# Two norms in whole passes behind a convolution, or by lots of two batches inside it

**Profiler page.** One profiled execution on the slowest core, in us unless ns is written; L12 is line 12 of the kernel. 1 busy time (PEld: TensorE's weight loads), 2 busy tenths in 40 slices (PEclk: granted clock), 3 DMA queues, 4 the chain that ended last, 5 costly groups with the idle time before them and its releaser, 6 DMA issues.

```text
span 1419.9 us, 15893 instructions
## 1 busy us (share of the span) xinstructions
PE 1162.0 (82%) x4825; PEld 692.0 (49%) x4825; DVE 928.3 (65%) x2037; ACT 457.7 (32%) x872; POOL 482.5 (34%) x445
## 2 busy tenths in 40 slices
PE   3899999922856674999999989999998996499990
PEld 1444444411435543555555645555565664277770
DVE  5788888866669787667676667666764665332324
ACT  3544445335423365121221322112132322233330
POOL 4778888952235231400000000000000566155551
PEclk9999999975978898899999999999999997699995
DMA  4311112100000014000019000000000112434415
GB/s 138 111 58 58 57 58 76 39 0 1 0 1 0 1 38 170 9 23 16 21 65 377 15 8 23 15 22 22 1 16 15 44 54 67 123 102 118 114 43 187
DMA packets 60190, 81.86 MB, mean 58 GB/s; under 512 B 8620, under 2 KB 34623, under 8 KB 59617
## 3 DMA queue, kind: packets, MB, share of 16 engines
q1 hardware_dynamic: 55201, 72.54, 16.2%
q0 software_dynamic: 4672, 8.55, 1.9%
q10 hardware_dynamic: 256, 0.03, 0.0%
HBM read 33.77 MB, written 31.99 MB: 46 GB/s over the span
## 4 chain that ended last, share of the span: by engine, by line
PE 63%; DVE 19%; issue 7%; ACT 4%; POOL 4%; DMA 1%; SPq 1%; POOLq 0%; DVEq 0%; ACTq 0%
PE banks L1554 44%; PE banks L1429 7%; PE banks L1589 2%; PE banks L1361 2%; PE banks L1362 2%; DVE X L1917 1%; PE banks L1370 1%; DVE arena L688 1%; POOL arena L954 1%; DVE arena L1837 1%; DVE q_small L655 1%; ACT XN L1161 1%; POOL arena L961 1%; DVE arena L1868 1%; DVE arena L2018 1%
## 5 line engine op out<-in xcount | busy, mean ns | idle before, releaser
L1554 PE MATMUL banks<-arena 128*128 128x128 f32 (+4 forms) x1480 | 386.6, 399 | 6.6 <-DVE arena L2103 3.1
L1554 PEld LDWEIGHTS banks<-arena 128*128 128x128 f32 (+1 forms) x1480 | 203.9, 190 | 87.8 <-issue 59.8
L1429 PE MATMUL banks<-arena,ident 128*128 128x512 f32 x368 | 175.1, 608 | 10.4 <-DVE arena L1868 9.4
L1025 POOL IOTA arena<- 128x32 f32 x1 | 0.2, 204 | 485.8 <-DVE ttt_val_w L2110 485.8
L2045 DVE TENSOR_TENSOR arena<-banks,arena 128x512 f32<-128x512 f32 x64 | 44.2, 691 | 132.4 <-ACT arena L1253 132.4
L954 POOL TENSOR_TENSOR arena<-arena 128x512 f32<-128x512 f32 x96 | 112.2, 1194 | 17.1 <-ACT arena L1098 17.1
L1057 POOL DMA_INDIRECT expert_out_scratch<-arena x80 | 80.8, 1010 | 96.9 <-DVE arena L2305 75.8
L1429 PEld LDWEIGHTS banks<-arena,ident 128*128 128x128 f32 x368 | 67.7, 194 | 88.0 <-issue 64.9
L1868 DVE TENSOR_TENSOR arena<-arena,banks 128x512 f32<-128x512 f32 x152 | 96.1, 675 | 0.5 <-PE banks L1429 0.5
L1256 ACT ACTIVATE arena<-banks 128x512 f32<-128x512 f32 x64 | 38.2, 597 | 146.3 <-PE banks L1589 146.3
L1554 PEld LDWEIGHTS banks<-ttt_proj_w,arena 128*128 128x128 f32 x512 | 68.1, 195 | 32.2 <-ACT arena L1256 30.2
(11 more groups left out here) (319 smaller groups left out, 2106.6 us busy)
## 6 DMA issues: line engine op xcount, KB each, us to landing
arena<-arena SPq DMA_DIRECT2D x64, 224.0 KB
arena<-expert_in_scratch SPq DMA_DIRECT2D x16, 580.5 KB
expert_in_scratch<-arena SPq DMA_DIRECT2D x4, 1225.5 KB
expert_in_scratch<-arena SPq DMA_DIRECT2D x5, 967.5 KB
arena<-kT_scratch SPq DMA_DIRECT2D x16, 256.0 KB, 2.7
arena<-k_scratch SPq DMA_DIRECT2D x16, 256.0 KB, 2.7
arena<-in_L_ffn_W_dram SPq DMA_DIRECT2D x16, 256.0 KB, 3.0
arena<-expert_out_scratch SPq DMA_DIRECT2D x8, 512.0 KB, 7.3
```

Source lines behind the costliest of these rows:

```text
L1429: m = nc.tensor.matmul(bank[ACC[b % 2]][:], ident[:], src, start=first, stop=last)
L1554: return nc.tensor.matmul(out_, lhsT, rhs, start=start, stop=stop)
```

**Starting point.**

| | us |
|---|---|
| median of three runs | 1417.37 (1416.18 to 1418.85) |
| the profiled execution | 1421.92 |
| its span in the trace | 1419.9 |
| TensorE (matmul) busy | 1162.0, 82% |
| VectorE busy | 928.3, 65% |
| GpSimd busy | 482.5, 34% |
| ScalarE busy | 457.7, 32% |
| last residual of the convolution added | at 296.77 |
| first transposes of the feed-forward | at 343.98 |

**Reference program.**

```python
x = x + _L0_attn_ref(_layernorm(x), W_pe, b_pe, stt_energy, W_fc, gamma, beta)
x = x + _L0_ffn_ref(_layernorm(x), w_gate, w_up, w_down)
...
def _L0_attn_ref(x, ...):          # a convolution of 31 taps with weights per token
    ...
    for kk in range(K):
        out = out + w[:, :, kk:kk + 1] * padded[:, kk:kk + l, :]
    v = conv_loc @ W_fc.T + residual
    mu, var = mean(v), var(v)                     # over the 128 of one token
    return (v - mu) / sqrt(var + EPS) * gamma + beta

def _L0_ffn_ref(x, ...):           # every operand rounded to 4-bit levels in blocks of 16
    gate, y = fp4_linear(x, w_gate), fp4_linear(x, w_up)
    return fp4_linear(silu(gate) * y, w_down)
```

**Modification.** Group norm, first sum and second norm are cut into lots of two batches (the second norm: of four) and put into the convolution's orders from the third batch on: `ga` makes a lot's variance on VectorE, GpSimd takes its root (`pow`), `gb` makes scale and shift, `gn` lets ScalarE apply both in one pass, GpSimd multiplies by gamma, `gx` adds two batches to `X` and takes their statistics; `la` and `lb` do the same as `ga` and `gb` for the second norm of batches 0 to 3. Batches 6 and 7 follow behind the convolution, woven into the first feed-forward groups. ScalarE's square roots go there. The feed-forward's buffers for the first product move to space that the convolution doesn't use at its end, and the weights are turned in the last batch.

```diff
-DVE_ORDER = "t scan t t scale t t t pr0 t t t t pr1 res mx0 t pr2 t t t mx1 t pr3 t t mx2 t mx3 t quant sum".split()
-ACT_ORDER = "w1 rows sig0 cvT en0 w2 sig1 en1 sig2 en2 sig3 en3 exp0 exp1 exp2 exp3 w0 xn".split()
+DVE_ORDER = "t scan t t scale gb t t t pr0 t t t t pr1 res mx0 ga t pr2 t t t mx1 gx t pr3 la t t mx2 t mx3 lb t quant sum".split()
+ACT_ORDER = "w1 rows sig0 cvT en0 w2 sig1 en1 sig2 en2 sig3 en3 exp0 exp1 exp2 exp3 w0 xn gn".split()
...
+LOTS = [(0, 8), (8, 16), (16, 24), (0, 16), (24, 32), (16, 32)]
+GN_LOTS, LN2_LOTS = (0, 1, 2, 4), (3, 5)
...
 # GpSimd, in and behind batch b of the convolution
+                    if b == NB - 1 and u == 1:
+                        times_gamma(4)
+                        times_gamma(5)
+                    if b == NB - 1 and u == 2:
+                        lot_root(pool, 3)
                 x_beta(b)
-            for b in range(NB):
-                pool.wait_ge(centred.sem, centred.at((b + 1) * TPB))
-                pool.tensor_tensor(out=XN[:, b * TPB:(b + 1) * TPB, :], ... op=ALU.mult)
+                if b in (2, 4, 6):
+                    lot_root(pool, b // 2 - 1)
+                if b in (4, 6):
+                    times_gamma(b - 4)
+                    times_gamma(b - 3)
...
             round_divide(pool, 0)
+            lot_root(pool, 4)
+            round_divide(pool, 1)
+            scaled_back(0)
+            times_gamma(6)
+            times_gamma(7)
...
+            round_divide(pool, 2)
+            scaled_back(1)
+            lot_root(pool, 5)
 # ScalarE
+                    elif kind == "gn" and b in (3, 5, 7):
+                        group_normalised((b - 3) // 2)
+                    elif what == "sig0":
+                        weights_turned()              # in the last batch
+            normalised2(0)
+            normalised2(1)
             conv_turned(NB - 1)
...
             round_small(act, 0)
+            group_normalised(3)
+            normalised2(2)
             round_small(act, 1)
+            normalised2(3)
 # VectorE
+            def first_sum(b):
+                dve.wait_ge(xbeta_ready.sem, xbeta_ready.at(b + 1))
+                dve.wait_ge(gamma_applied.sem, gamma_applied.at(b + 1))
+                nc.vector.tensor_tensor(XB[:, b, :], XNB[:, b, :], XB[:, b, :], ALU.add).then_inc(x1_ready.sem, x1_ready.unit)
+                dve.wait_ge(x1_ready.sem, x1_ready.at(b + 1))
+                for n in range(b * TPB, (b + 1) * TPB):
+                    nc.vector.bn_stats(stats[:, n, :], X[:, n, :]).then_inc(ln["stats"].sem, ln["stats"].unit)
...
+                    elif kind == "ga" and b in (2, 4, 6):
+                        lot_ve(dve, b // 2 - 1, n_stats[0])
+                    elif kind == "gb" and b in (3, 5, 7):
+                        lot_rstd(dve, (b - 3) // 2)
+                    elif kind == "gx" and b in (5, 7):
+                        first_sum(b - 5)
+                        first_sum(b - 4)
+                    elif kind == "la" and b == 7:
+                        lot_ve(dve, 3, n_stats[0])
+                    elif kind == "lb" and b == 7:
+                        lot_rstd(dve, 3)
+            first_sum(4)
+            first_sum(5)
+            block_maxima(dve, 0)
+            block_maxima(dve, 1)
             scaled(NB - 1)
             residual(NB - 1)
+            lot_ve(dve, 4, n_stats[0])
+            level_bits(dve, 0)
+            level_add(dve, 0)
+            level_less(dve, 0)
+            lot_rstd(dve, 4)
...
             for k in range(1, NB):
...
+                if k == 1:
+                    first_sum(6)
+                    first_sum(7)
+                    lot_ve(dve, 5, n_stats[0])
+                elif k == 2:
+                    lot_rstd(dve, 5)
 # TensorE, in the last batch, where the others make the next batch's first gates
+                    elif what == "G0":
+                        turn_weights()
```

More of the change, by code:

```diff
@@ L223, in build @@
         xbeta_ready = signal("xbeta_ready")
-        centred = e_exp.again(NB * NG)
+        centred = counts_made.again(1)
         gamma_applied = signal("gamma_applied")
@@ L234, in build @@
         o4 = NT * FI
+        xq = view(o4, 2, L)
+        xqT = view(o4 + 2 * L, 2, L)
+        silu = view(o4 + 4 * L, 2, FI)
+        o4 += 4 * L + 2 * FI
         hq = view(o4, 2, TPB, FP)
@@ L238, in build @@
         o4 += 2 * FP
[L239 to L243, removed]
+        o8 = max(o, o4 + 5 * QN)
+        x_tmp = [view(o8 + i * L, L) for i in range(6)]
+        h_tmp = [view(o4 + i * QN, QN) if i < 5 else view(o8 + 6 * L, QN) for i in range(6)]
+        assert o8 + 6 * L + QN <= 30000
         WNc = sb("WNc", P, 3 * FC, P)
-        q_tmp = view(o4, 6, QN)
-        assert o4 + 6 * QN <= 30000
         q_small = sb("q_small", P, 8, QN // 16)
@@ L442, in build @@
               "mm": fc.again(NB), "logits": res_ready.again(NB), "shifted": logits_shifted,
-              "exp": e_exp.again(NB * NG + NT), "step": fp4_step.again(9 + 4 * 2 * NB), "prefix_mm": wqT_mm.again(2),
+              "exp": e_exp.again(NB * NG), "step": fp4_step.again(9 + 4 * 2 * NB), "prefix_mm": wqT_mm.again(2),
               "choice": level_step.again(3 * 2 * NB), "place": nrm_step.again(7 * NB), "scale": unit_ready.again(NB),
-              "index": wq_ready.again(5), "ve": ln["ve"].again(5), "inv": ln["std"].again(5),
+              "index": wq_ready.again(5), "ve": ln["ve"].again(9), "inv": ln["std"].again(9),
               "xn": ln["out"].again(3 * NT), "put": q_scaled, "counted": q_ready}
@@ L504, in layernorm_stats @@
                 nc.vector.bn_stats(stats[:, n, :], src[:, n, :]).then_inc(ln["stats"].sem, ln["stats"].unit)
+        ROOT_OF = {0: 1, 1: 2, 4: 9}
+        STEPS_BEFORE = {0: 0, 1: 11, 4: 22 + 6 * 10}
+        LOTS = [(0, 8), (8, 16), (16, 24), (0, 16), (24, 32), (16, 32)]
+        GN_LOTS, LN2_LOTS = (0, 1, 2, 4), (3, 5)
+        assert NT == 32 and NB == 8
         def layernorm_ve(dve, r, eps, n0=0, n1=NT):
-            dve.wait_ge(ln["stats"].sem, ln["stats"].at(n1 if r < 2 else r * NT))
+            dve.wait_ge(ln["stats"].sem, ln["stats"].at(n1 if r < 2 else 4 * NT))
+            base = STEPS_BEFORE[r]
             mean_e, m2_e, mean_o, m2_o = (stats[:, n0:n1, f] for f in (1, 2, 4, 5))
@@ L511, in layernorm_ve @@
             v = nc.vector
-            each = 11
             v.tensor_tensor(t0, mean_e, mean_o, ALU.add).then_inc(ln["step"].sem, ln["step"].unit)
-            dve.wait_ge(ln["step"].sem, ln["step"].at(r * each + 1))
+            dve.wait_ge(ln["step"].sem, ln["step"].at(base + 1))
             v.tensor_tensor(t1, mean_e, mean_o, ALU.subtract).then_inc(ln["step"].sem, ln["step"].unit)
-            dve.wait_ge(ln["step"].sem, ln["step"].at(r * each + 2))
+            dve.wait_ge(ln["step"].sem, ln["step"].at(base + 2))
             v.tensor_tensor(t2, m2_e, m2_o, ALU.add).then_inc(ln["step"].sem, ln["step"].unit)
-            dve.wait_ge(ln["step"].sem, ln["step"].at(r * each + 3))
+            dve.wait_ge(ln["step"].sem, ln["step"].at(base + 3))
             v.scalar_tensor_tensor(t3, t1, 0.25, t1, ALU.mult, ALU.mult).then_inc(ln["step"].sem, ln["step"].unit)
-            dve.wait_ge(ln["step"].sem, ln["step"].at(r * each + 4))
+            dve.wait_ge(ln["step"].sem, ln["step"].at(base + 4))
             v.tensor_scalar(mu, t0, 0.5, None, ALU.mult).then_inc(ln["step"].sem, ln["step"].unit)
-            dve.wait_ge(ln["step"].sem, ln["step"].at(r * each + 5))
-            if r == 2:
-                v.tensor_scalar(shift[:], mean[:], -1.0, None, ALU.mult).then_inc(shift_ready.sem, shift_ready.unit)
+            dve.wait_ge(ln["step"].sem, ln["step"].at(base + 5))
             v.scalar_tensor_tensor(t1, t2, 1.0 / D, t3, ALU.mult, ALU.add).then_inc(ln["step"].sem, ln["step"].unit)
-            dve.wait_ge(ln["step"].sem, ln["step"].at(r * each + 6))
+            dve.wait_ge(ln["step"].sem, ln["step"].at(base + 6))
             v.tensor_scalar(v_e, t1, eps, None, ALU.add).then_inc(ln["ve"].sem, ln["ve"].unit)
@@ L532, in layernorm_inv @@
             v = nc.vector
-            each = 11
-            dve.wait_ge(ln["std"].sem, ln["std"].at(r + 1))
+            base = STEPS_BEFORE[r]
+            dve.wait_ge(ln["std"].sem, ln["std"].at(ROOT_OF[r]))
             v.reciprocal(t0, root).then_inc(ln["step"].sem, ln["step"].unit)
-            dve.wait_ge(ln["step"].sem, ln["step"].at(r * each + 7))
+            dve.wait_ge(ln["step"].sem, ln["step"].at(base + 7))
             v.tensor_tensor(t1, t0, t0, ALU.mult).then_inc(ln["step"].sem, ln["step"].unit)
-            dve.wait_ge(ln["step"].sem, ln["step"].at(r * each + 8))
+            dve.wait_ge(ln["step"].sem, ln["step"].at(base + 8))
@@ L539, in layernorm_inv @@
             v.tensor_tensor(t2, t1, v_e, ALU.mult).then_inc(ln["step"].sem, ln["step"].unit)
-            dve.wait_ge(ln["step"].sem, ln["step"].at(r * each + 9))
+            dve.wait_ge(ln["step"].sem, ln["step"].at(base + 9))
```

(126 more changed lines are left out.)

**Predicted.** No single engine but a chain from the convolution's last residual to the feed-forward's fourth group was the limit: 342.5 us in place of 351.50, 9 us less, perhaps 1 us more from TensorE, giving 1407 us, range 1396 to 1416.

**After the run.** New time over old: 1.0091, so slower.

The kernel became slower: median 1433.27 us (1430.82 to 1434.54, 9 runs) against 1420.02 us before (10 runs); ratio 1.0091, 95% interval 1.0078 to 1.0104. The profiled execution took 1430.58 us, its span is 1428.1 us against 1419.9 before. The medians lie 13.3 us apart, the two profiled executions 8.7: that of before took longer than its median (1421.92 against 1420.02), that of after less (1430.58 against 1433.27), at a mean granted TensorE clock of 0.921 and 0.928. The traces therefore account for about 8 us of the loss; no trace shows where the other 5 arise.

The account below looks back on a forecast made before the run.

Parts of the forecast that it names:

- the norm work behind the convolution shrinks: Behind the last residual only a short chain for batches 6 and 7 is left, woven into the first three feed-forward groups.
- the last residual comes about 14 us later: End of the convolution: added norm work moves the last residual from 296.77 us some 14 us later, to about 311.
- bad case: In the convolution VectorE and GpSimd hold each other up by 25 us instead of 14: about 1419 us; slower, chance 0.07.
- four large operations that took 1.26 us each: In the norm, VectorE operations on two SBUF operands go at a busy GpSimd's pace: 5.05 us for four.
- the products by gamma (5.2 us): GpSimd, which ends the last batch, gets four more products by gamma ahead of that end, 1.3 us each.
- four first sums: VectorE gets four first sums inside or right behind the last batch, about 0.70 + 0.89 = 1.6 us each.
- GpSimd's products and roots are part of the price: Ahead of the last batch's end GpSimd gets four products by gamma, 5.2 us, and small roots without a figure.
- 351.50 us was the fourth group: Feed-forward before the change: the fourth group's levels, first at the steady pace, are cut at 351.50 us, 54.7 after the residual.
- The estimate of 342.5 us for the fourth group: Feed-forward after the change: the fourth group's levels come at 342.5 us in place of 351.50, so 9 us less.
- nothing changes from the fourth group on: Feed-forward from the fourth group's levels on: no change, so the 9 us gained there stay.
- The order of the last batch: In the last batch VectorE gets small steps of several lots and two block maxima ahead of the last scaling; no separate size.

**Why the prediction was wrong.**

The main cause of the loss: **the small norm steps that the change puts between VectorE's taps read and write SBUF alone, and beside a busy GpSimd they wait for its operations.** The steps are those of a lot (two or four batches normed together): variance, scale and shift, on 8 or 16 columns. One lot's variance took 4.21 us inside the convolution and 0.93 us behind it, with the same seven operations, and the long steps ended 0.03 us after a GpSimd operation did. With the steps of the four lots inside the convolution rewritten, so that none reads two SBUF operands, the variance took 1.20 us with two operations more, and the kernel took 1411.19 us (ratio to before 0.9953) where the change as made took 1433.27 (1.0091). Nothing else of the change was touched in that run. The waits lie on the path because VectorE works in order: taps, gates and maxima of the convolution stand behind each step.

- **That the norm work behind the convolution shrinks: right.** The prediction put 31.5 us from the last residual to the levels of the fourth feed-forward group (the step that rounds its values). It was 35.7 us (326.75 to 362.44), where the kernel before needed 61.9 (296.77 to 358.64).
- **That the last residual comes about 14 us later: this step failed.** It came 30.0 us later (296.77 to 326.75), more than the 25 us that the prediction named for its bad case. The mechanism was named, from four large operations that took 1.26 us each beside GpSimd's products, but it was not carried into the sum: the prediction priced the products by gamma (5.2 us) and four first sums at their own size (1.6 us each), called the roots and the lots' steps small and gave them no figure. The first sums took 0.63 to 0.98 us without their statistics, near the 0.70 assumed. The lots were what was missed: on 8 columns each took 4.2 us for the variance and 3.6 to 4.4 for scale and shift, the one on 16 columns 2.8 and 4.6, in all 31.6 us of VectorE for four lots. With the steps in PSUM the residual came 15.8 us later than before (312.56), about what had been forecast.
- **That GpSimd's products and roots are part of the price: not in the kernel as changed.** With products and powers taken out of the convolution the last residual stayed where it was (327.2 us against 326.75), and the time was 1428.91 us, a ratio to before of 1.0064 whose interval (1.004 to 1.0089) overlaps that of the change. Once the small steps are fast this work does show: VectorE then waited 5.45 us for one power. What that costs was not measured by itself. The roots were not small either, see below.
- **That 351.50 us was the fourth group: a misreading.** Those were the third group's levels; the fourth's came at 358.64. The chain of before has it two rounds of levels later than the second group's at 344.27:

```profile
358.64 0.69 DVE banks L681
```

The estimate of 342.5 us for the fourth group, set against 358.64, would have meant 16 us less and not 9, so the misreading is not what made the forecast too low.

- **That nothing changes from the fourth group on: wrong by 4.6 us.** From its levels to the eighth group's the kernel before took 26.9 us (358.64 to 385.55), after the change 31.5 (362.44 to 393.92). The two rounds behind the fourth group's levels take 9.46 and 8.90 us where the kernel before took 6.89 each, which is the whole difference; in each of them ScalarE now makes the second norm of a late batch, 1.64 us ahead of the copy that the next products wait for, in its timeline after:

```profile
364.67 1.64 ACT L1195 ACTIVATE XN<-X,shift,rstd 128x128 f32<-128x128 f32 x4
366.21 0.58 ACT L1245 ACTIVATE arena<-banks 128x512 f32<-128x512 f32 x1
368.62 0.46 ACT L1253 ACTIVATE arena<-banks 128x352 f32<-128x352 f32 x1 [1.83 <-PE banks L1550]
...
374.37 1.64 ACT L1195 ACTIVATE XN<-X,shift,rstd 128x128 f32<-128x128 f32 x4
```

This was read from the trace and not tried by itself. The steps together, in the traces: 30.0 us lost up to the residual, 26.2 gained from there to the fourth group's levels, 4.6 lost behind them, 8.4 us lost in all; the forecast had 14 lost and, counted to 351.50, 23 gained.

- **The order of the last batch** was seen (maxima ahead of the last scaling) and taken as part of the 14 us. Changed alone, with GpSimd's taps and VectorE's scaling first, it brought the kernel to 1424.72 us (1.0052), and together with the steps in PSUM to 1406.25 (0.9912). That this lies next to the 1407 us of the forecast is partly luck, since the forecast was for the order as made and the steps in SBUF. What the two runs show is that the plan of the change can gain 0.9%, and that the waiting steps and this order turned it into a loss.

The Trainium skill, page "SBUF — State Buffer", section "Who interferes with whom", has the rule that would have pointed to these steps: a VectorE instruction with two SBUF inputs contends with a GpSimd instruction that reads SBUF, one in a 2-port mode, which tensor_scalar can enter, contends with GpSimd too, and whoever starts second waits until the other has finished. One with at most one SBUF input outside those modes does not contend. The traces agree: 1.08 to 1.24 us for the steps that waited, 0.15 to 0.17 us for the same kinds of steps with an operand in PSUM, and no change for statistics with one SBUF input (0.87 us). That tensor_scalar was in a 2-port mode when it waited (1.08 us) no run here shows.

**What to carry to other kernels.**

Before putting small VectorE steps beside a busy GpSimd, count the operations that read two SBUF operands, and tensor_scalar on SBUF, and price each at up to one GpSimd operation (here 1.1 to 1.2 us in place of 0.17), not at its own size; a chain of five or seven steps that looked free in a queue with idle time cost 2.8 to 4.6 us each time. Temporaries in PSUM take such steps out of the conflict, and columns left free in a bank that the same engine already owns at that moment are enough. In an in-order queue, what releases the other engines (here the last scaling) goes ahead of what only prepares later work: moved there, it took the ratio from 1.0091 to 1.0052.

**What the hardware showed that was not expected.**

GpSimd's power is slow for its size: 1.64 us on 8 columns and 2.91 us on 16, more than its product on 512 columns (1.27 us); a difference on the same 8 columns took 0.20 us. From its timeline after:

```profile
276.96 1.64 POOL L573 TENSOR_TENSOR std<-ve,minus_half 128x8 f32<-128x8 f32 x1
...
297.41 4.28 POOL L1007 TENSOR_TENSOR arena<-arena 128x512 f32<-128x512 f32 x3
...
305.01 2.91 POOL L573 TENSOR_TENSOR std<-ve,minus_half 128x16 f32<-128x16 f32 x1 [0.60 <-DVE ve L568]
307.88 3.38 POOL L1007 TENSOR_TENSOR arena<-arena 128x512 f32<-128x512 f32 x3
```

The conflict seems to go both ways: three GpSimd taps took 4.28 us beside VectorE's first sums (298.13 to 300.7 us) and 3.38 us next to the short steps 10 us later. And one wait doesn't buy a free run: within one lot's variance three of seven steps waited anew (1.08 to 1.24 us), each for about one operation of GpSimd.
